# Perceiver layer on one core: the output projection of the cross attention moved from a stage of its own into the attention's units

## The chip, the cores and the metric

One Trainium2 chip, one of its cores. The metric is the device time of one launch in microseconds, median of several runs; the profile is of one further execution. All arithmetic is float32, done on TensorE in passes of the type float32r.

## What is computed

The whole layer is three residual steps on x (256 rows of 1024): cross attention over 4096 context rows and the 256 latent rows, causal self attention, and a linear layer with adapters. The part that changes is the last line of the first step:

```
x = x + xattn(layernorm(x), ctx)          # this step
x = x + attn(layernorm(x))
x = x + ffn(layernorm(x))

xattn: q = rms_norm(latents @ Wq)  (32 heads of 128)
       k = rms_norm(kv @ Wk), v = kv @ Wv   (8 heads, kv = context and latents, 4352 rows)
       out = softmax(q k^T / sqrt(128)) v
       return out @ Wo                      # 4096 x 1024 weights
```

## The kernel before, in words

Every float32 operand of a large product is split in a high and a low part of type float32r: the high part is a copy by ScalarE (ACT), the low part a subtraction by VectorE (DVE) or GpSimd (POOL). A product is three matmuls, high x high, high x low, low x high (PASSES).

The program is a row of blocks. Each engine has its own instruction list in a block, hand-ordered, and the engines meet at a block's end. The blocks are: `project_inputs` (keys, queries and values, stored to HBM), `cross_attention`, `project_attention`, `self_attention`, `feed_forward`.

**cross_attention.** The work is 16 units of two heads (u = 0 to 15; two units share keys and values), each of 17 steps (s = 0 to 16) of two key tiles. PE's order in a step (L1219 to L1230) is: `scores(u, s, 0)` (three matmuls and the spread maxima, L1175 and L1185), a place 0, `scores(u, s, 1)` (three), a place 1, then the weighting of the values of two steps before in halves of three matmuls (`weigh_values`, L1202), with a place 2 between the halves. The places (`SLOTS`, L921 to L941) take single matmuls of other work, in the spare banks 6 and 7 in turn: 34 of them compute the products from which DVE takes the row maxima of the *next* unit (L179, L187); "shift" spreads those maxima over a bank (L1185, copied by L1305); "sum" at (2, 2) and "spread" at (4, 2) finish the *previous* unit's normalisation (L971, L985, L989, L977, L995). In unit 15 there is no next unit, so the places stay empty but for sum and spread.

For each step DVE subtracts the maxima in one bank (`less_maxima`, L1316), ACT takes the exponential (L1247), copies the probabilities for the sums (L1260) and writes their high part (L1267), DVE writes the low part (L1321), POOL adds the copies (L1132). Scores rotate through the banks 0 to 4, so PE waits for the low part of two steps before. Near a unit's end, in step 15, `minus_maxima` (L193, L196) builds the diagonal of the next unit's maxima. SyncE (SP) issues all DMAs: keys, queries and values of coming units.

A unit's output is copied from PSUM (L982), normed, split in two parts by POOL (L1001, L1003) and stored to `o_scratch` in HBM (`store`, L1008).

**The projection.** `Projection` works in groups of two heads: `load_weights` (L256, 1 MB), `load_outputs` (L260, 512 KB, back from `o_scratch`), `high` (L266), `low` (L270), `product` (L250, six matmuls). The first groups are projected within unit 15: weights split by ACT and DVE at `SPLIT_AT`, products at `PRODUCT_AT` and behind the last pairs. To give ACT room for it, in unit 15 DVE makes the copies of the probabilities (`last_copy`, L1335), and ACT makes none. The rest is `project_attention` (L1455), a loop over pairs of groups, with everything accumulated in four banks over all 16 groups; beside it the pieces 0 to 5 of the self attention's weights (`load_piece`, L1441; `high_piece`, L1447; `low_piece`, L1451), 128 x 1536 each, are loaded into one buffer and split. Its end adds the four banks to x (L1560) and norms the rows of tile 0 (`layer_norm_tile`, L102 to L113).

**self_attention** starts with the transposes of the normed rows (L1645), their high and low parts (L1789, L1859), and the products with the 8 weight pieces (L1680): per row tile t, 8 pieces of 9 matmuls. Tile 1 is normed by DVE meanwhile and transposed before piece 4 of tile 0's products.

Of the kernel before, what the change touches and what calls it, by code (L numbers as in the profile page):

```python
# [30 lines left out]
P = 128  # L31
# [41 lines left out]
class Core:  # L73


    def __init__(self, nc, stack):
        self.nc, self.stack = nc, stack
        self.psum = stack.enter_context(nc.psum_tensor("psum", [P, 8, BANK], F32))
        self.ident = self.sbuf("ident", [P, P])
        self.ones = self.sbuf("ones", [P, P])  # L80
        self.minus_half = self.sbuf("minus_half", [P, P])[:, 0:KV_HEADS]
        self.x = self.sbuf("x_rows", [P, ROW_TILES, HID])
# [39 lines left out]
PROJECTION_WORDS = 4 * UNIT_HEADS * HID + 2 * UNIT_HEADS * 2 * ROWS  # L122
# [3 lines left out]
MAX_WORDS = 2 * UNIT_TILES * P + P  # L126
# [4 lines left out]
class Shared:  # L131
# [4 lines left out]

    def __init__(self, core, stack):
        self.core, self.ps = core, core.psum
        keysT_even = core.sbuf("keysT_hi0", [P, KEYS], F32R, stack=stack)
        core.sbuf("place_of_projection", [P, PROJECTION_WORDS], stack=stack)  # L140
        self.keysT_lo = core.sbuf("keysT_lo", [P, KEYS], F32R, stack=stack)
        self.queries = core.sbuf("queries", [P, 3, 2, BANK], F32R, stack=stack)
# [3 lines left out]
        self.minus_max = maxima[:, :, MAX_CHUNKS + 1, :]  # L146
        self.keysT_hi = [keysT_even, core.sbuf("keysT_hi1", [P, KEYS], F32R, stack=stack)]
# [6 lines left out]
        self.s_ost = core.sem("x_o_stored")  # L154
# [43 lines left out]

    def load_values(self, eng, v_scratch, j, at, loaded):
        eng.dma_start(self.values[:, at, :, :].bitcast(F32), v_scratch[j, :, at, :, :]).then_inc(loaded, 16)  # L200
# [23 lines left out]
class Projection:  # L224
# [3 lines left out]
    HEADS = 2  # L228

    def __init__(self, core, wo, o_scratch, stack):  # L230
        self.wo, self.o_scratch = wo.rearrange("(h p) n -> p h n", p=P), o_scratch
        self.w_raw = core.sbuf("wo_raw", [P, 2, self.HEADS, HID], stack=stack)
        core.sbuf("rest_of_even_keys", [P, KEYS - 2 * self.HEADS * HID], stack=stack)
        self.w_part = [core.sbuf(f"wo_part{n}", [P, 2, self.HEADS, HID], F32R, stack=stack) for n in range(2)]
        self.outT = core.sbuf("oT_parts", [P, 2, self.HEADS, 2, ROWS], F32R, stack=stack)
        self.s_w = [core.sem(f"p_w_loaded{n}") for n in range(2)]
        self.s_o = [core.sem(f"p_o_loaded{n}") for n in range(2)]
        self.s_whi = core.sem("p_w_hi")
        self.s_wlo = core.sem("p_w_lo")
        self.s_mm = core.sem("p_products")  # L240

    def banks(self, t):

        return slice(6, 8) if t == 0 else slice(0, 2)

    def product(self, eng, ps, par, t, g, start, stop):

        for n, (s, m) in enumerate(PASSES):
            for half, bank in enumerate(((6, 7), (0, 1))[t]):
                mm = eng.matmul(ps[:, bank, :], self.outT[:, par, g, s, t * P:(t + 1) * P],  # L250
                                self.w_part[m][:, par, g, half * BANK:(half + 1) * BANK],
                                start=(start and n == 0), stop=(stop and n == 2))
        return mm

    def load_weights(self, eng, i, par):
        eng.dma_start(self.w_raw[:, par, :, :],  # L256
                      self.wo[:, bass.ds((2 * i + par) * self.HEADS, self.HEADS), :]).then_inc(self.s_w[par], 16)

    def load_outputs(self, eng, i, par):
        eng.dma_start(self.outT[:, par, :, :, :].bitcast(F32),  # L260
                      self.o_scratch[:, bass.ds((2 * i + par) * self.HEADS, self.HEADS), :, :]).then_inc(self.s_o[par], 16)

    def high(self, eng, i, par, g):

        eng.wait_ge(self.s_w[par], 16 * (i + 1))
        eng.activation(self.w_part[0][:, par, g, :], self.w_raw[:, par, g, :], ACT.Copy).then_inc(self.s_whi, 1)  # L266

    def low(self, eng, i, par, g):
        eng.wait_ge(self.s_whi, (2 * i + par) * self.HEADS + g + 1)
        eng.tensor_tensor(self.w_part[1][:, par, g, :], self.w_raw[:, par, g, :],  # L270
                          self.w_part[0][:, par, g, :].bitcast(F32), ALU.subtract).then_inc(self.s_wlo, 1)


def project_inputs(core, a, own, shared, q_scratch, k_scratch, v_scratch):
# [14 lines left out]
    wq_first = core.sbuf("wq_part0_first", [P, HALF_TILES, KV], F32R, stack=own)  # L289
    core.sbuf("rest_of_even_keys_place", [P, KEYS - HALF_TILES * KV], stack=own)  # L290
    w_part = [core.sbuf("wkv_part0", [P, HID_TILES, KV], F32R, stack=own)]
    rows = core.sbuf("key_rows", [P, 2, HID], stack=own)
    wq_rest = [core.sbuf(f"wq_part{n}_{name}", [P, HALF_TILES, KV], F32R, stack=own)
               for n, name in ((0, "last"), (1, "first"), (1, "last"))]
    q_part = [core.sbuf(f"q_part{n}", [P, 2, GROUP, ROWS], F32R, stack=own) for n in range(2)]
    w_raw = core.sbuf("w_raw", [P, 2, KV], stack=own)
    v_out = core.sbuf("v_out", [P, 2, KV], stack=own)
    w_part.append(core.sbuf("wkv_part1", [P, HID_TILES, KV], F32R, stack=own))
# [620 lines left out]


def slot_numbers():  # L921

# [1353 lines left out]
```

## Time and profile before

| | us |
|---|---|
| median of 3 runs | 2189.09 (2188.06 to 2189.57) |
| the profiled execution, its own time | 2190.21 |
| its span | 2188.4 |
| PE busy | 2109.7, 96% |
| DVE busy | 1413.4, 65% |
| ACT busy | 1153.1, 53% |
| POOL busy | 761.8, 35% |

The span is the time between the first and last instruction that the profiler saw; 1.8 us lie around it. PE's matmuls overlap at their ends, so the start of one to the start of the next is its price, not its duration. "Idle before" in a timeline stands in brackets, with the instruction that ended it. The granted clock is 1.00 where TensorE ran at 2.4 GHz throughout and 0.5 where at 1.2 GHz.

### The profile page before, as it was taken

What the parts mean: (1) busy time and instruction counts of PE and PEld (TensorE: products, weight loads), DVE (VectorE), ACT (ScalarE), POOL (GpSimd) and SP (SyncE); (2) the same over time, 40 slices, a digit from 0 to 9 for tenths busy, and PEclk for the clock granted to TensorE, in tenths of its full rate; (3) what the DMA queues carried; (4) which work ended last, traced back from release to release, by engine and by line L of the source; (5) the groups of instructions that cost most, each with busy time, mean ns of one, the idle gap of its engine ahead of it and who ended that gap; (6) DMA issues with size and microseconds to landing.
All of it is one profiled execution on the core that took longest, in us unless ns stands there. A gap on an engine that the chain in (4) does not pass through costs nothing. (4 is left out here: it accounts for less than half of the span.)

```text
span 2188.4 us, 25972 instructions
## 1 busy us (share of the span) xinstructions
PE 2109.7 (96%) x9766; PEld 1721.1 (79%) x9766; DVE 1413.4 (65%) x1834; ACT 1153.1 (53%) x1451; POOL 761.8 (35%) x364
## 2 busy tenths in 40 slices
PE   7999999999999999999999999999999997898789
PEld 6888888888888888788888888888888875676567
DVE  5344344584233222699999999999999986454754
ACT  3222223362111111588888888888888884242642
POOL 1111111110000000366767767677667765300000
PEclk9999999999999999999999999999999998999799
DMA  5444444686454544304040222213040301292232
GB/s 173 135 142 122 139 135 153 202 301 220 144 195 145 165 146 131 142 10 183 20 183 20 102 91 85 118 47 156 10 183 20 141 40 68 75 335 101 89 62 96
DMA packets 174966, 274.98 MB, mean 126 GB/s; under 512 B 24560, under 2 KB 131312, under 8 KB 169744
## 3 DMA queue, kind: packets, MB, share of 16 engines
q1 hardware_dynamic: 174864, 273.62, 36.6%
q8 instruction: 64, 1.05, 0.2%
q14 instruction: 38, 0.31, 0.0%
HBM read 184.47 MB, written 89.13 MB: 125 GB/s over the span
## 5 line engine op out<-in xcount | busy, mean ns | idle before, releaser
L1132 POOL TENSOR_TENSOR probs_sums<-probs_sums,probs_copies 128x1024 f32<-128x1024 f32 x256 | 621.6, 2428 | 694.3 <-ACT probs_copies L1260 652.0
L520 PE MATMUL psum<-wkv_part,key_rowsT_part 128*128 128x512 f32 x3264 | 758.1, 391 | 11.3 <-DVE wkv_part L753 11.3
L520 PEld LDWEIGHTS psum<-wkv_part,key_rowsT_part 128*128 128x128 f32 x3264 | 611.9, 188 | 137.8 <-issue 10.1
L1202 PE MATMUL psum<-probs_part,values 128*128 128x512 f32 x1632 | 439.2, 395 | 0.6 <-DVE probs_part L1321 0.6
L187 DVE TENSOR_REDUCE maxima<-psum 128x1 f32<-128x512 f32 (+1 forms) x544 | 367.4, 686 | 55.2 <-PE psum L179 54.2
L1247 ACT ACTIVATE psum<-psum 128x1024 f32<-128x1024 f32 x326 | 277.8, 867 | 179.7 <-DVE psum L1316 179.7
L1202 PEld LDWEIGHTS psum<-probs_part,values 128*128 128x128 f32 x1632 | 305.0, 188 | 71.0 <-issue 7.8
L1175 PE MATMUL psum<-queries,keysT_hi 128*128 128x512 f32 x1088 | 338.8, 393 | 11.1 <-DVE probs_copies L1335 8.7
L1321 DVE TENSOR_TENSOR probs_part<-psum,probs_part 128x1024 fp32r<-128x1024 f32 x326 | 334.0, 1038 | 2.5 <-ACT probs_part L1267 1.7
L1267 ACT ACTIVATE probs_part<-psum 128x1024 fp32r<-128x1024 f32 x326 | 281.5, 885 | 0.4
L1260 ACT ACTIVATE probs_copies<-psum 128x1024 f32<-128x1024 f32 (+1 forms) x288 | 249.5, 884 | 7.7
L1175 PEld LDWEIGHTS psum<-queries,keysT_hi 128*128 128x128 f32 x1088 | 203.3, 189 | 55.7 <-issue 13.5
L496 POOL TENSOR_TENSOR rms_small<-rms_small,minus_half 128x8 f32<-128x8 f32 x42 | 68.9, 1640 | 438.6 <-DVE rms_small L788 438.6
L179 PE MATMUL psum<-keysT_hi,queries 128*128 128x512 f32 (+1 forms) x576 | 215.7, 384 | 0.0
L1175 PE MATMUL psum<-queries,keysT_lo 128*128 128x512 f32 x544 | 213.4, 392 | 0.0
L1316 DVE TENSOR_TENSOR psum<-psum,minus_max_rows 128x512 f32<-128x512 f32 x272 | 190.2, 699 | 30.7 <-PE psum L1175 30.5
L669 ACT ACTIVATE squares<-psum 128x1024 f32<-128x1024 f32 x42 | 43.0, 1024 | 295.5 <-PE psum L520 280.9
L784 DVE TENSOR_REDUCE rms_small<-squares 128x8 f32<-128x1024 f32 x42 | 51.2, 1219 | 194.3 <-ACT squares L669 194.3
L179 PEld LDWEIGHTS psum<-keysT_hi,queries 128*128 128x128 f32 x576 | 108.3, 188 | 31.6 <-DVE maxima L187 10.3
L1175 PEld LDWEIGHTS psum<-queries,keysT_lo 128*128 128x128 f32 x544 | 102.7, 189 | 22.2
L250 PE MATMUL psum<-wo_part,oT_parts 128*128 128x512 f32 x384 | 96.7, 410 | 21.8 <-DVE wo_part L270 11.8
L1185 PE MATMUL psum<-minus_max_diagonal,ones_f32r 128*128 128x512 f32 x288 | 112.8, 392 | 3.5 <-ACT ones_f32r L1270 3.5
(168 smaller groups left out, 1727.6 us busy)
## 6 DMA issues: line engine op xcount, KB each, us to landing
k_scratch<-q_part SPq DMA_DIRECT2D x68, 512.0 KB, 4.3
key_rows<-in_ctxT SPq DMA_DIRECT2D x64, 512.0 KB, 5.5
keysT_hi<-k_scratch SPq DMA_DIRECT2D x8, 2176.0 KB, 11.1
v_scratch<-w_raw SPq DMA_DIRECT2D x17, 1024.0 KB, 5.1
v_scratch<-v_out SPq DMA_DIRECT2D x17, 1024.0 KB, 5.1
values<-v_scratch SPq DMA_DIRECT2D x8, 2048.0 KB, 8.8
wo_raw<-in_Wo SPq DMA_DIRECT2D x16, 1024.0 KB, 6.9
values<-v_scratch SPq DMA_DIRECT2D x7, 2304.0 KB, 8.2
```

The lines of the kernel that those rows point to most:

```text
L179: mm = eng.matmul(self.ps[:, bank, at], self.queries[:, u % 3, 0, c * P:(c + 1) * P], self.keysT_hi[u // 2 % 2][:, chunk * BANK:chunk * BA ...
L187: return eng.tensor_reduce(self.peaks[:, u % 2, c:c + count, chunk], self.ps[:, bank, :].rearrange("p (c n) -> p c n", c=count), AX.X, ALU ...
L520: mm = eng.matmul(ps[:, bank + half, :], rowsT[s][:, par, k, :], w_part[m][:, k, half * BANK:(half + 1) * BANK], start=(k == 0 and n == 0) ...
L1132: eng.tensor_tensor(sums[:, u % 2, :, :], sums[:, u % 2, :, :], copies[:, adds(u, s) % 2, :, :], ALU.add).then_inc(s_add, 1)
L1175: mm = eng.matmul(ps[:, bank, :], (keysT_hi[u // 2 % 2], keysT_lo)[k][:, at], queries[:, u % 3, q, :], start=(i == 0), stop=(t == 1 and i ...
L1185: return eng.matmul(ps[:, bank, :], ones_r[:, :], spike[:, u % 2, :, :].rearrange("p c n -> p (c n)"), start=start, stop=True)
L1202: mm = eng.matmul(ps[:, O_BANK, :], values[:, 2 * s + t, v, :], probs[p][:, n % 3, t, :], start=(s == 0 and t == 0 and i == 0), stop=(s == ...
L1247: ins = eng.activation(ps[:, banks, :], ps[:, banks, :], ACT.Exp)
L1260: ins = eng.activation(target[:, tiles, :], ps[:, banks, :], ACT.Copy)
L1267: ins = eng.activation(probs[0][:, n % 3, tiles, :], ps[:, banks, :], ACT.Copy)
L1316: eng.tensor_tensor(ps[:, bank, :], ps[:, bank, :], minus_rows[:, u % 2, :], ALU.add).then_inc(s_less, 1)
L1321: ins = eng.tensor_tensor(probs[1][:, n % 3, tiles, :], ps[:, banks, :], probs[0][:, n % 3, tiles, :].bitcast(F32), ALU.subtract)
```

## The change

The block `project_attention` is gone, with `o_scratch` and all stores and loads of outputs. A unit's split outputs stay in `o_part` (two buffers, by parity). Its two heads' weights are loaded at the unit's start into one buffer (`wo_raw`), split in four halves of a head's rows (128 x 512) by ACT in steps 5, 7, 9, 11 and by POOL in steps 8, 10, 12, 14, and multiplied in the next unit at four new places of six matmuls, (9, 2), (11, 2), (13, 2), (15, 2). DVE adds each bank of sums to the rows of x. Units 14 and 15 are projected behind the attention's last pairs, in the banks 6, 7, 3 and 4. In unit 15 ACT makes the copies, as in the other units. The first four pieces of the self attention's weights are loaded in unit 15 into a ring of four buffers; pieces 4 to 7 are loaded, and all low parts but the first made, in `self_attention`, that of piece 4 by POOL. The copy of the ones to float32r and the first spreading of maxima move from the head of `cross_attention` into `project_inputs`. Buffers are placed anew; the arithmetic of the remaining parts is unchanged.

```diff
+OUT_AT = [(s, 2) for s in (9, 11, 13, 15)]
+OUT_HIGH_AT, OUT_LOW_AT = {5: 0, 7: 1, 9: 2, 11: 3}, {8: 0, 10: 1, 12: 2, 14: 3}
...
+            if u < UNITS - 1:
+                work.update({at: ("out", k) for k, at in enumerate(OUT_AT)})
...
 sync, cross_attention:
             shared.load_late_values(eng, v_scratch, 0)
+            out.load_weights(eng, 0)
...
-                if u == UNITS - 2:
-                    project_weights(0)
-                    project_weights(1)
-                outputs.store(eng, u - 1)
+                out.load_weights(eng, u)
...
+            for k in range(then.RING):
+                then.load_piece(eng, a, k)
+            eng.wait_ge(s_s, PAIRS)
+            then.load_tables(eng, a)
...
 gpsimd:
+                        wait_projected(eng, u - 3)
                         outputs.split(eng, u - 1)
+                    if s in OUT_LOW_AT:
+                        out.low(eng, u, OUT_LOW_AT[s])
...
 tensor:
+            def project(u, t, half, bank, start=True, stop=True):
+                eng.wait_ge(outputs.s_olo, u + 1)
+                eng.wait_ge(out.s_wlo, out.PIECES * (u + 1))
+                for n, (s, m) in enumerate(PASSES):
+                    for g in range(UNIT_HEADS):
+                        mm = eng.matmul(ps[:, bank, :], outputs.o_part[:, u % 2, g, s, t * P:(t + 1) * P],
+                                        out.w_part[m][:, u % 2, g, half * BANK:(half + 1) * BANK],
...
             weigh_values(PAIRS - 2, 1)
-            project(1, 0, 0)
-            project(1, 0, 1).then_inc(out.s_mm, 1)
-            project(1, 1, 0)
+            eng.wait_ge(s_used, len(SLOTS))
+            for half in range(2):
+                project(LAST - 1, 0, half, ROW_BANKS[0] + half, True, False)
             weigh_values(PAIRS - 1, 0)
             weigh_values(PAIRS - 1, 1)
-            project(1, 1, 1).then_inc(out.s_mm, 1)
+            for half in range(2):
+                project(LAST - 1, 1, half, ROW_BANKS[1] + half, True, False)
+            outputs.sum_keys(eng)
+            outputs.spread_sums(eng)
+            for t in range(ROW_TILES):
+                for half in range(2):
+                    mm = project(LAST, t, half, ROW_BANKS[t] + half, False, True)
+                mm.then_inc(out.s_mm, 1)
...
 scalar:
                     exponential(n)
-                    if u < LAST:
-                        copy(u, s)
-                    elif s in SPLIT_AT:
-                        c, g = SPLIT_AT[s]
-                        out.high(eng, c // 2, c % 2, g)
+                    copy(u, s)
                     high_probs(n)
+                    if s in OUT_HIGH_AT:
+                        if OUT_HIGH_AT[s] == 0:
+                            wait_projected(eng, u - 2)
+                        out.high(eng, u, OUT_HIGH_AT[s])
+            eng.wait_ge(s_pv, PAIRS)
+            then.high_piece(eng, 0)
+            outputs.high_output(eng)
+            for k in range(1, then.RING):
+                then.high_piece(eng, k)
...
 vector:
+                elif kind == "out":
+                    at = slice(k % 2 * BANK, (k % 2 + 1) * BANK)
+                    ins = eng.tensor_tensor(core.x[:, k // 2, at], ps[:, bank, :], core.x[:, k // 2, at], ALU.add)
...
             low_probs(PAIRS - 1)
+            outputs.take_output(eng, LAST)
+            outputs.invert_sums(eng)
+            outputs.norm_output(eng)
+            outputs.low_output(eng)
+            then.low_piece(eng, 0)
+            then.add_projected(eng, out, 0)
+            layer_norm_tile(eng, core.x, then.normed, then.stats, then.mv, 0, then.s_ln, then.s_var, then.s_rstd)
...
 self_attention, sync:
+            for k in range(own.RING, HID_TILES):
+                own.load_piece(eng, a, k)
 gpsimd:
+            own.low_piece(eng, own.POOL_PIECE)
 scalar:
-            for t in range(ROW_TILES):
-                high(t, t + 1, 6)
-                own.high_piece(eng, own.BESIDE + t)
+            own.high_piece(eng, 4)
+            high(0, 1, 6)
+            own.high_piece(eng, 5)
+            own.high_piece(eng, 6)
+            high(1, 2, 6)
+            own.high_piece(eng, 7)
 vector:
+            own.low_piece(eng, 1)
+            low(0, 1, 6)
+            own.low_piece(eng, 2)
+            own.low_piece(eng, 3)
+            own.add_projected(eng, out, 1)
+            layer_norm_tile(eng, core.x, normed, stats, mv, 1, s_ln, s_var, s_rstd)
+            own.low_piece(eng, 5)
+            own.low_piece(eng, 6)
+            low(1, 2, 6)
+            own.low_piece(eng, 7)
```

## Rows read from the trace of the kernel before

**Rows 1.** The page, busy time: us, share of the span, instructions

```profile
PE 2109.7 (96%) x9766; PEld 1721.1 (79%) x9766; DVE 1413.4 (65%) x1834; ACT 1153.1 (53%) x1451; POOL 761.8 (35%) x364
```

**Rows 2.** Windows: us, busy (count) PE, PEld, DVE, ACT, POOL, then PEclk, DMA, GB/s

```profile
893.00:1796.40 903.40, 901.85 (x3999) 735.28 (x4000) 839.02 (x1171) 759.39 (x916) 625.84 (x281) 1.00 0.24 93
1796.40:1887.35 90.95, 72.02 (x287) 55.00 (x287) 61.64 (x68) 40.70 (x47) 49.75 (x22) 0.92 0.13 46
1887.35:1994.50 107.15, 87.69 (x360) 69.22 (x359) 51.67 (x47) 39.24 (x36) 3.25 (x4) 0.93 0.66 239
```

**Rows 3.** PE's timeline, unit 15 to self attention: start, us, operation, count, [idle before]

```profile
1796.45 0.62 PE L1175 MATMUL psum<-queries,keysT_hi 128*128 128x512 f32 x2
...
1799.39 0.61 PE L1175 MATMUL psum<-queries,keysT_hi 128*128 128x512 f32 x2
...
1843.17 2.90 PE L250 MATMUL psum<-wo_part,oT_parts 128*128 128x512 f32 x6 [8.79 <-issue]
...
1848.85 1.64 PE L1202 MATMUL psum<-probs_part,values 128*128 128x512 f32 x6
...
1892.02 7.33 PE L250 MATMUL psum<-wo_part,oT_parts 128*128 128x512 f32 x24 [3.31 <-DVE wo_part L270]
1899.19 0.95 PE L971 MATMUL psum<-ones,key_sums 128*128 128x1 f32 x8
...
1905.58 1.02 PE L977 MATMUL psum<-inverse_sums_diagonal,ones 128*128 128x512 f32 x2
...
1994.52 10.67 PE L1680 MATMUL psum<-a_w_part,a_xnT_part 128*128 128x512 f32 x36 [2.37 <-DVE a_xnT_part L1859]
```

**Rows 4.** Waits in the attention, 893 to 1887: total us, times, longest

```profile
PE psum L1175 <- DVE probs_copies L1335: 8.7, 8, 2.8
```

**Rows 5.** PE's timeline in unit 13, six matmuls and what follows them

```profile
1718.11 1.52 PE L1202 MATMUL psum<-probs_part,values 128*128 128x512 f32 x6
1719.47 0.61 PE L1175 MATMUL psum<-queries,keysT_hi 128*128 128x512 f32 x2
```

**Rows 6.** DVE's timeline, ends of the units 13 and 14

```profile
1731.74 0.70 DVE L1316 TENSOR_TENSOR psum<-psum,minus_max_rows 128x512 f32<-128x512 f32 x1
...
1733.72 0.69 DVE L196 TENSOR_TENSOR minus_max_diagonal<-ident,maxima 128x512 fp32r<-128x512 f32 x1
...
1736.63 0.68 DVE L1305 COPY minus_max_rows<-psum 128x512 f32<-128x512 f32 x1
...
1796.97 0.68 DVE L1305 COPY minus_max_rows<-psum 128x512 f32<-128x512 f32 x1
```

**Rows 7.** ACT's timeline, step 5 of unit 12, exponential and high part

```profile
1637.26 1.01 ACT L1247 ACTIVATE psum<-psum 128x1024 f32<-128x1024 f32 x1 [1.32 <-DVE psum L1316]
...
1639.22 1.02 ACT L1267 ACTIVATE probs_part<-psum 128x1024 fp32r<-128x1024 f32 x1
```

**Rows 8.** POOL's timeline, the addition of step 14 of unit 12

```profile
1670.93 2.42 POOL L1132 TENSOR_TENSOR probs_sums<-probs_sums,probs_copies 128x1024 f32<-128x1024 f32 x1 [0.88 <-ACT probs_copies L1260]
```

**Rows 9.** SP's issue of values, unit 12; landing of values (L200), of weights (L256)

```profile
1622.65 0.33 SPq L200 DMA_DIRECT2D values<-v_scratch  x1
...
DMA to landing us min/median/max: 4.2/8.6/10.3
...
DMA to landing us min/median/max: 4.7/6.9/11.5
```

**Rows 10.** DVE's sum for tile 0, and PE's transposes behind the block's end

```profile
1984.29 1.22 DVE L1560 TENSOR_TENSOR x_rows<-psum,x_rows 128x1024 f32<-128x1024 f32 x1
...
1990.20 1.94 PE L1645 MATMUL psum<-ident,a_xn 128*128 128x128 f32 x8 [4.10 <-PEq L1466]
```

**Rows 11.** DMA issues, 1990 to 2030: engine, KB each, median us to landing

```profile
a_w_raw<-in_wv SPq DMA_DIRECT2D x1, 128.0 KB, 3.2
```

**Rows 12.** POOL's and DVE's timelines in step 2 of unit 15

```profile
1808.30 2.39 POOL L1132 TENSOR_TENSOR probs_sums<-probs_sums,probs_copies 128x1024 f32<-128x1024 f32 x1 [6.58 <-DVE probs_copies L1335]
...
1808.35 2.89 DVE L989 TENSOR_TENSOR inverse_sums_diagonal<-ident,inverse_sums 128x512 f32<-128x512 f32 x1
```

More of the change, by code:

```diff
@@ L224 @@
 class Projection:
[L228 to L237, printed above, removed]
+    PIECES = 2 * UNIT_HEADS
@@ L242, in banks @@
[L242 to L271, printed above, removed]
+        self.s_mm = core.sem("p_last_products")
+        self.s_xd = core.sem("p_x_sums")
+    def piece(self, tile, n):
+        return tile[:, n // 2, n % 2 * BANK:(n % 2 + 1) * BANK]
+    def load_weights(self, eng, u):
+        wait(eng, self.s_wlo, self.PIECES * u)
+        eng.dma_start(self.w_raw[:, :, :], self.wo[:, u * UNIT_HEADS:(u + 1) * UNIT_HEADS, :]).then_inc(self.s_w, 16)
@@ new lines, in high, with low @@
+    def high(self, eng, u, n):
+        eng.wait_ge(self.s_w, 16 * (u + 1))
+        eng.activation(self.piece(self.w_part[0][:, u % 2, :, :], n), self.piece(self.w_raw, n),
+                       ACT.Copy).then_inc(self.s_whi, 1)
+    def low(self, eng, u, n):
+        eng.wait_ge(self.s_whi, self.PIECES * u + n + 1)
+        eng.tensor_tensor(self.piece(self.w_part[1][:, u % 2, :, :], n), self.piece(self.w_raw, n),
+                          self.piece(self.w_part[0][:, u % 2, :, :], n).bitcast(F32), ALU.subtract).then_inc(self.s_wlo, 1)
@@ L305, in project_inputs @@
     weights = core.sbuf("norm_weights", [P, 4], stack=own)
+    core.sbuf("rest_of_projection", [P, 172], stack=own)
+    wq_rest.append(wq_half(1, "first"))
+    k_out = core.sbuf("k_out", [P, 2, KV], stack=own)
+    rows = core.sbuf("key_rows", [P, 2, HID], stack=own)
+    q_part = [core.sbuf(f"q_part{n}", [P, 2, GROUP, ROWS], F32R, stack=own) for n in range(2)]
+    wq_rest.append(wq_half(1, "last"))
+    v_out = core.sbuf("v_out", [P, 2, KV], stack=own)
+    w_raw = core.sbuf("w_raw", [P, 2, KV], stack=own)
+    w_part.append(core.sbuf("wkv_part1", [P, HID_TILES, KV], F32R, stack=own))
+    rowsT = [core.sbuf(f"key_rowsT_part{n}", [P, 2, HID_TILES, P], F32R, stack=own) for n in range(2)]
     s_const = core.sem("i_ident_loaded")
@@ L707, in _ @@
             key_squares(0, 0)
+            eng.wait_ge(s_fill, 2)
+            eng.activation(core.ones_r[:, :], core.ones[:, :], ACT.Copy).then_inc(s_ones, 1)
             high(1, 0)
@@ L981, in take_output @@
         eng.wait_ge(self.s_pv, STEPS * (u + 1))
+        wait(eng, self.s_olo, u)
         eng.tensor_copy(self.o_raw[:, :], self.ps[:, self.O_BANK, :]).then_inc(self.s_oc, 1)
@@ L1025, in norm_output, with high_output, low_output, cross_attention @@
         self.norm(eng, UNITS - 1, self.LAST_SPREAD_BANK).then_inc(self.s_lnorm, 1)
-    def split_output(self, eng, u):
+    def high_output(self, eng):
+        u = UNITS - 1
         eng.wait_ge(self.s_lnorm, 1)
-        self.split(eng, u)
-def cross_attention(core, shared, out, own, q_scratch, k_scratch, v_scratch, o_scratch):
+        eng.activation(self.o_part[:, u % 2, :, 0, :], self.rows(), ACT.Copy).then_inc(self.s_ohi, 1)
+    def low_output(self, eng):
+        self.low(eng, UNITS - 1)
+def cross_attention(core, a, shared, out, then, own, q_scratch, k_scratch, v_scratch):
     nc, ps = core.nc, core.psum
@@ L1422, in __init__ @@
         self.stepT = core.sbuf("a_step_outT", [P, 2, P], stack=stack)
-        self.small = core.sbuf("a_small", [P, ROW_TILES * KV_HEADS, 4, GROUP], stack=stack)
-        self.s_w = core.sem("a_qkv_weights_loaded")
+        self.s_w = [core.sem(f"a_qkv_weights_loaded{n}") for n in range(self.RING)]
         self.s_whi = core.sem("a_qkv_weights_hi")
         self.s_wlo = core.sem("a_qkv_weights_lo")
-        self.piece = self.w_raw[:, :, :].rearrange("p two n -> p (two n)")[:, 0:QKV].unsqueeze(1)
+        self.s_wlop = core.sem("a_qkv_weights_lo_by_pool")
         self.s_x = core.sem("a_tables_loaded")
@@ L1568, in self_attention, with add_projected @@
-def self_attention(core, a, own, adapters):
+        eng.tensor_tensor(self.w_part[1][:, k, :], self.ring[:, k % self.RING, :], self.w_part[0][:, k, :].bitcast(F32),
+                          ALU.subtract).then_inc(self.s_wlop if k == self.POOL_PIECE else self.s_wlo, 1)
+    def add_projected(self, eng, out, t):
+        eng.wait_ge(out.s_mm, t + 1)
+        x, bank = self.core.x[:, t, :].rearrange("p (b n) -> p b n", n=BANK), (6, 3)[t]
+        eng.tensor_tensor(x, self.core.psum[:, bank:bank + 2, :], x, ALU.add).then_inc(out.s_xd, 1)
+        eng.wait_ge(out.s_xd, t + 1)
@@ L1573, in self_attention @@
+def self_attention(core, a, own, out, adapters):
     nc, ps = core.nc, core.psum
@@ L2218, in perceiver_layer @@
         with ExitStack() as place:
-            projection = Projection(core, a["Wo"], o_scratch, place)
+            projection = Projection(core, a["Wo"], place)
+        with ExitStack() as place:
+            buffers = SelfBuffers(core, place)
         with ExitStack() as place:
```

318 lines of the change are left out of this document (91 added, 227 removed).

## The prediction

> **What bounds the kernel now.** I read the busy table of the page first, then the windows by stage, then PE's timeline with its waits, and last the other engines around the places that change. PE is busy 96% of the span [rows 1], so the question is where the missing part lies. By stage [rows 2], units 0 to 14 of the attention keep PE busy 901.9 of 903.4 us at a granted clock of 1.00. The last unit, 15, has 72.0 of 91.0 us at 0.92, and the stretch from its last weighting to the first product of the self attention 87.7 of 107.2 us at 0.93. So a matmul in units 1 to 14 is paid at PE's best price, and one in the last 198.1 us before the self attention (1796.45 to 1994.52) stands in a stretch full of holes. The reader is to see these in [rows 3, 4]: eight waits of unit 15 for DVE's copies of the probabilities (L1335), 8.7 us together, the longest 2.8; 8.79 us ahead of the first projection product, whose outputs come back from HBM behind a store of unit 14; 3.31 us for split weights behind the block's end. After the long hole 13 matmuls take 5.68 us (1843.17 to 1848.85), 0.44 each, the 1.2 GHz level.
>
> Price of a matmul at the upper level: six take 1.36 us, 0.2267 each [rows 5]. A unit lasts 60.34 us (L1305, 1736.63 to 1796.97) [rows 6].
>
> **The change, part by part.**
>
> *Projection in units 1 to 14.* Four places of 6 matmuls a unit, 336 of the 384 of L250; the other 48 stay behind unit 15. 336 x 0.2267 = **76.2 us**, all on the path, as PE has no idle time there. For this to be the whole cost the others must keep up. DVE gains four sums, PSUM plus x, the form of L1316, 0.70 us [rows 6]: 2.8 us in a unit that grows by 5.4. ACT gains four halves of a weight, about 0.6 us each; exponential to the end of the high part takes it 2.98 of the 3.4 us of a step [rows 7], with a half 3.6. Steps 5 and 7 overrun by 0.2, which the idle 0.4 of the next takes up. POOL gains four 512-wide subtractions; an addition of 1024 takes 2.42 us, so some 1.3 each, at steps 8 to 14 where 1.0 us is idle in each step and every second step is a long one [rows 8]. Weight loads stay 16 of 1 MB, now one a unit; 16 stores and 16 loads of outputs (512 KB each) go, and no wait of PE is left on them. In an even unit SP issues the weights behind 2 MB of values, at 1622.65 in unit 12, which land 8.6 us later (median; 10.3 at most); 4.7 to 6.9 us behind that is 1636 to 1638 [rows 9], and ACT asks for them when it has done the sixth step, at 1640.2 [rows 7]: no wait, with 2 us to spare. Queued behind that wait of ACT is the next exponential. The sums and the split cost nothing as long as these margins hold; the rivals say what if not.
>
> *Unit 15.* DVE's copies go back to ACT. PE has 13 matmuls a step, 2.94 us, as its first step shows [rows 3]; ACT 3.0, and 0.6 more at four steps. The ring of score banks closes in two steps: subtraction 0.70, ACT's three passes 2.98, low part about 1.2, three matmuls 0.9, semaphores about 0.4: 6.2, 3.1 a step. With the halves I take 3.15; bounds 2.94 (PE alone) and 3.9 (no better than the mean now, with its products taken out). From the unit's start, S: last scores end at S + 16 x 3.15 + 1.8 + 0.5 (sums, spreading) = S + 52.7. Then 12 weightings, 12 products of unit 14 (they hide the last passes), 6 weightings, 12 products: 42 x 0.2267, to S + 62.2.
>
> *The tail of unit 15's own output* is a chain: sums 0.95, spreading 1.02 [rows 3], between them reciprocal and diagonal 0.95, then norm 0.75, ACT's high part 0.7, low part 0.7, semaphores 0.4: S + 67.7. Its first 12 products at the mean of the 24 behind the 3.31 us hole, 7.33 / 24 = 0.305: S + 71.4. DVE's sum for tile 0 to PE's transposes took 5.91 us, of them 1.14 for the sum of tile 1, which moves behind them [rows 10]: 4.8, S + 76.2. (Reciprocal, norm and parts are costed by the 512-wide operations of rows 6.)
>
> *Start of the self attention.* New: ACT stands first on weight piece 4, whose three DMAs SP issues only in this block, and the high part of the turned rows, until now right behind the 1.94 us of transposes, is queued behind it. The three issues, at 0.33 and more each [rows 9], bring the last one about 1.1 us behind the first, and it lands 3.2 us later [rows 11]: 4.3; bounds 3.2 and 6. Piece 1.5, then 4.32 - 1.94 = 2.38 from the high part to the first product [rows 3, 10]: **S + 84.4**. PE waits about 3.9 us longer here than now. The norm of tile 1 goes behind two low pieces and a sum on DVE (1.8 + 1.8 + 1.2) and ends about S + 94; the first half of PE's products ends about S + 95: hidden, with 1 us of cover. If the cover is gone, PE's second transposes are late by as much.
>
> *Start of the attention.* The copy of the ones and the first spreading leave the head of the block for the input stage: -0.7 us there, about +0.2 in the stage that takes them.
>
> **Sum.** 76.2 - 0.5 + 84.4 - 198.1 = **-38.0 us**. The profiled execution took 2190.2 us (1.8 around its span of 2188.4) and would become 2152.2; the median of the runs is 1.1 lower, 2189.1, and becomes **2151 us**.
>
> **A rule weighed.** The diagonal of the inverse sums (L989, both inputs in SBUF) took 2.89 us when POOL's addition had started 0.05 us ahead of it; the same form at L196 takes 0.69 [rows 6, 12]. The Trainium skill, "SBUF — State Buffer", section "SBUF: two separate sides", calls the port pair that VectorE and GpSimd share "an exclusive lock, not a bandwidth split"; the one that comes second stands for the other's whole instruction. By that rule, with which the trace agrees at this row, four more POOL operations a unit can catch what was never caught; rival A prices it from rows.
>
> **Rivals.**
>
> A. *DVE is caught by POOL at each unit's end.* L196 now runs in the gap between two additions: it starts at 1733.72, one unit earlier 1673.38, and POOL's addition ends at 1673.35 [rows 6, 8]. After the change DVE first stands for the product at (15, 2), and comes to L196 5.0 us into the step, while POOL's fourth subtraction runs from about 3.9 to 5.2. If DVE gets in next, this costs 0.3 us, hidden. If POOL's next addition, ready at 4.9, goes first, L196 ends at 8.4; PE, who needs it at 6.9, waits, and the next subtraction is 2 us late: 1.6 us x 14 = 23, **2174**. For it: the order in rows 12. Against: there DVE came second, here it already stands. 0.15.
>
> B. *Unit 15 stays slow*, at 3.9 us a step: 16 x 0.75 = 12 us, **2163**. For it: ACT gets three passes and weights. Against: the first step at 2.94. 0.10.
>
> C. *Slower: late weights in even units.* Place: ACT's wait ahead of its sixth exponential. At the latest landing on record, 11.5 us [rows 9], behind values at 10.3, unit 12's weights come at 1644.4, 4.3 us late; PE stops and returns at the lower level, 13 matmuls at 0.44, 2.7 us. Seven even units x 7.0 = 49, minus 38: **2200**. It turns the change at 5.4 us a unit. Against: the median has 2 us to spare. 0.03.
>
> D. *One of the four places a unit makes PE wait* as it did for DVE's copies: (8.7 - 2.8) / 7 = 0.84 us [rows 4], 14 x 0.84 = 12, **2163**. Against: the banks alternate and DVE has 0.7 us free in the long steps. 0.07.
>
> **How the numbers follow.** The forecast has 0.65. Its own range: a pace of 2.94 gives -3.3, no wait for piece 4 -3.9, together 2144; a landing at 6 and a pace of 3.4 give +5.7, 2157. B and D lie at 2163, A at 2174, so 2144 to 2175 leaves out C and edges of the rest. About 0.2% (4.4 us) is what a measurement of this kernel can tell from no change. Faster by more: the forecast, A, B and D, less 0.04 for two of them together: 0.93. Within it 0.03. Slower: C and 0.01 for what I don't see: 0.04.
>
> **What would show it.** Units 1 to 14 of 65.8 us with PE above 99%. L196 near 0.7 us and no wait of PE on it, else A. Unit 15 from its first score to its last weighting in 60 us, else B. ACT idle on a DMA of the self attention's weights ahead of the turned rows, about 4 us. The first product of the self attention 36 to 40 us earlier than 1994.5. The forecast is wrong if PE idles over 5 us in units 1 to 14.

## The result, and the profile after

| | before | after |
|---|---|---|
| median of 4 runs, us | 2189.1 (2188.06 to 2189.57) | 2170.22 (2170.05 to 2172.36) |
| the profiled execution's span, us | 2188.4 | 2168.4 |

The ratio is 0.9919 (95% interval 0.9905 to 0.9934): faster by 18.9 us, where 38 were forecast. The time lies in the stated range, between the forecast and the rival at 2174; no rival of the prediction describes where it went, though.

First the windows of the kernel after, cut where those of before were cut (columns as in [rows 2]):

```profile
100.00:400.00 300.00, 300.00 (x1411) 246.38 (x1410) 128.04 (x131) 76.83 (x79) 40.25 (x26) 1.00 0.44 135
...
908.90:1887.25 978.35, 977.59 (x4334) 798.51 (x4335) 873.86 (x1226) 787.77 (x976) 706.40 (x341) 1.00 0.24 92
1887.25:1974.78 87.53, 73.87 (x311) 57.12 (x309) 47.92 (x59) 64.28 (x75) 53.55 (x28) 0.93 0.18 67
1974.78:2168.40 193.62, 168.20 (x1086) 130.95 (x1086) 111.14 (x182) 83.79 (x221) 13.86 (x10) 0.92 0.28 84
```

The second line is units 0 to 14 with the new projection in them: 978.35 us with 0.8 us of PE idle, against 903.40 [rows 2]. The third is unit 15 and everything up to the first product of the self attention: 87.53, against 198.1. The last has not moved: from that product to the end 193.62 us, before 2188.4 - 1994.52 = 193.88. So far the change does what was forecast. What the reader should stumble on is where the second line begins. The cross attention starts at 908.95 us; before, it started at 892.85:

```profile
883.62 22.17 PE L519 MATMUL psum<-wkv_part,key_rowsT_part 128*128 128x512 f32 x95
908.95 0.70 PE L1180 MATMUL psum<-queries,keysT_hi 128*128 128x512 f32 x2 [3.16 <-PEq L368]
```

(PE's timeline of the kernel after.) The same place in the kernel before, whose 95 products take 21.69 us:

```profile
867.66 21.69 PE L520 MATMUL psum<-wkv_part,key_rowsT_part 128*128 128x512 f32 x95
892.85 0.50 PE L1185 MATMUL psum<-minus_max_diagonal,ones_f32r 128*128 128x512 f32 x1 [3.49 <-ACT ones_f32r L1270]
```

PE had been just as busy there, at a clock of 1.00, and no wait was added: what differs is that each product of context rows and key and value weights takes longer. The groups by line, first after, then before (busy us, mean ns of one | idle before):

```profile
L519 PE MATMUL psum<-wkv_part,key_rowsT_part 128*128 128x512 f32 x3264 | 773.0, 395 | 10.4 <-DVE wkv_part L758 10.4
```

```profile
L520 PE MATMUL psum<-wkv_part,key_rowsT_part 128*128 128x512 f32 x3264 | 758.1, 391 | 11.3 <-DVE wkv_part L753 11.3
```

The mean duration, 395 against 391 ns, understates it, since matmuls overlap. From one start to the next it is 231.4 ns after and 226.7 before, averaged over the starts between 540 and 880 us, where hardly anything else runs on PE; 4.7 ns on 3264 of them are 15.3 us.

The books, in spans, each stage against the same stage before: input stage +16.1, units 0 to 14 +74.7 (forecast 76.2 - 0.7, as the copy of the ones and the spreading left the head), unit 15 to the first self attention product 87.5 - 198.1 (forecast 84.4 - 198.1), the rest -0.3. The sum is -20.1 with these rounded terms; the spans differ by 20.0.

In the code of these products nothing differs but the place of the buffers in SBUF. A product takes its stationary operand from the turned rows (`key_rowsT_part`, 128 x 128) and its moving operand, 512 columns, from the weights (`wkv_part`). This is where each operand starts within a partition, as the built programs have it (bytes; the weights' two parts, and the high part of the turned rows; its low part lies 8192 behind):

```
             wkv_part0        wkv_part1        key_rowsT_part0
before        43648            166528           199296
 mod 256      128              128              128
after         59520            179264           212032
 mod 256      128               64               64
```

### The profile page after: what moved, and what is told of

It reads as the page before. It is cut to its first block and busy times, and to the rows that moved or that the text cites. A ratio compares the mean times of both kernels' runs of the same rounds, so it can differ in the third digit from the quotient of the medians.

```text
span 2168.4 us, 25910 instructions
## 1 busy us (share of the span) xinstructions
PE 2115.0 (98%) x9766; PEld 1716.4 (79%) x9766; DVE 1390.9 (64%) x1838; ACT 1167.1 (54%) x1504; POOL 844.2 (39%) x427
## 5 line engine op out<-in xcount | busy, mean ns | idle before, releaser
L519 PE MATMUL psum<-wkv_part,key_rowsT_part 128*128 128x512 f32 x3264 | 773.0, 395 | 10.4 <-DVE wkv_part L758 10.4
L1203 PE MATMUL psum<-probs_part,values 128*128 128x512 f32 x1632 | 447.1, 395 | 0.7 <-DVE probs_part L1333 0.7
L189 DVE TENSOR_REDUCE maxima<-psum 128x1 f32<-128x512 f32 (+1 forms) x544 | 367.3, 685 | 91.5 <-PE psum L181 91.4
L1266 ACT ACTIVATE probs_copies<-psum 128x1024 f32<-128x1024 f32 (+1 forms) x307 | 266.2, 884 | 8.2
L832 DVE TENSOR_TENSOR v_out<-psum,v_out 128x1024 fp32r<-128x1024 f32 x17 | 20.8, 1225 | 142.2 <-ACT v_out L700 142.2
```

Of the source, the lines that this page charges most:

```text
L189: return eng.tensor_reduce(self.peaks[:, u % 2, c:c + count, chunk], self.ps[:, bank, :].rearrange("p (c n) -> p c n", c=count), AX.X, ALU ...
L519: mm = eng.matmul(ps[:, bank + half, :], rowsT[s][:, par, k, :], w_part[m][:, k, half * BANK:(half + 1) * BANK], start=(k == 0 and n == 0) ...
L1203: mm = eng.matmul(ps[:, O_BANK, :], values[:, 2 * s + t, v, :], probs[p][:, n % 3, t, :], start=(s == 0 and t == 0 and i == 0), stop=(s == ...
L1266: ins = eng.activation(target[:, tiles, :], ps[:, banks, :], ACT.Copy)
```

## The experiments

**1. Placement, on the kernel after.** The theory: the shifted operands alone cost the 16 us. The rival: something that the change moved into the input stage does it, or the placement of other buffers.

```diff
-    core.sbuf("rest_of_projection", [P, 172], stack=own)
+    core.sbuf("rest_of_projection", [P, 188], stack=own)
```

The tile is a spacer that nothing uses; 16 elements more move all that lies behind it by 64 B.

> The changed kernel with 16 words more in the spare tile rest_of_projection, so that the parts of the turned rows and of the key and value weights behind it start 64 bytes further on, on the same class of addresses (a multiple of 128 bytes, 128 above a multiple of 512) as in the kernel before. Theory P (placement: operands of the input stage's matmuls that start 64 bytes off a multiple of 128 cost about 5 ns a matmul): the interval of two matmuls of L519 goes from 0.2315 back to 0.2267 us, the attention starts near 892.5 us instead of 909, and the time falls by 16 us, to about 2154. Rival Q (the two instructions that came into the input stage, or another order of its instructions, hold PE back): nothing changes, 2170.

Measured: 2155.1 (2153.23 to 2156.89), ratio to before 0.9858 (0.9842 to 0.9875). On another chip, once more:

> The padded changed kernel again, beside the one with the rows first, so that the two are timed on one chip. Expected as before: 2155, 31 us below the kernel before, matmuls of the input stage at 391 ns mean duration. If the placement theory were wrong and the first run of it an accident, it would be near 2170.

Measured: 2154.03 (2152.68 to 2155.85), ratio 0.9846 (0.9832 to 0.9859). The group's row and the attention's start are those of the kernel before:

```profile
L519 PE MATMUL psum<-wkv_part,key_rowsT_part 128*128 128x512 f32 x3264 | 757.6, 391 | 11.5 <-DVE wkv_part L758 11.5
```

```profile
892.98 0.70 PE L1180 MATMUL psum<-queries,keysT_hi 128*128 128x512 f32 x2 [3.15 <-PEq L368]
...
1871.23 0.61 PE L1180 MATMUL psum<-queries,keysT_hi 128*128 128x512 f32 x2
```

(Both are of the second run's trace.) From there to unit 15 978.25 us, and 87.52 more to the first product of the self attention at 1958.75: all as in the kernel after. The attention starts 16.0 us earlier than in the kernel after and 0.1 us later than in the kernel before, so the placement is 16.0 of the 16.1 us. The medians give a little less: 31.5 and 33.6 us below the kernel before on the same chip, where the kernel after was 18.9 below it, so 12.6 and 14.7 us come from the padding.

**2. Which distance?** The kernel before was shifted in its turn, with spacers at different places. Each kernel has one or two lines more, of this form (16 elements are 64 B):

```diff
+    core.sbuf("shift_rows", [P, 16], stack=own)
     rowsT = [core.sbuf(f"key_rowsT_part{n}", [P, 2, HID_TILES, P], F32R, stack=own) for n in range(2)]
```

64 B ahead of the turned rows:

> The kernel before, with 64 bytes inserted ahead of the two parts of the turned rows (rowsT, the stationary operand of L520) and nothing else. P with the stationary operand as the cause: median interval of L520 about 0.2315 us, the attention starts near 909 instead of 893, 2205 us. P with the moving operand (the weights' low part) as the cause: nothing changes here, 2189. Q: nothing changes, 2189.

64 B ahead of the weights' second part, and 64 more (as a second spacer) behind it, so that the rows move by 128:

> The kernel before, with 64 bytes inserted ahead of the low part of the key and value weights (wkv_part1, a moving operand of one matmul in three) and 64 behind it, so that rowsT stays on a multiple of 128 bytes. P with the moving operand: the interval rises for one matmul in three or for all, the attention starts 5 to 16 us later. P with the stationary operand, and Q: nothing changes, 2189.

64 B ahead of the weights' second part alone, so that it and the rows move together:

> The kernel before with 64 B ahead of the second weight part and of everything behind it: weights' low part and turned rows both start 64 B off a multiple of 128, as in the changed kernel, the weights' high part does not. Theory (each operand's own address counts): the input stage takes 15 to 20 us longer, 2203 to 2208, L521 at a mean duration of 395 to 397 ns. Rival (only the distance between the two operands counts, so that moving both by the same 64 B restores most matmuls): two of the three products of a step have one operand off and one not or both off by the same; the one with both off would be at the old price, so 2196 to 2200.

128 B ahead of the rows:

> Control: the kernel before with 128 B ahead of the turned rows, so that they move but stay at a multiple of 128. Theory (64 B off a multiple of 128 is what costs): no change, 2187 to 2190, L520 at a mean duration of 391 ns. Rival (any move from the address found by tuning costs, or 256 or 512 B boundaries count): 2195 to 2209.

The last expectation, of no change, fell: 2206.87. So it is not a multiple of 128 that is free. That also takes its meaning from the run with the weights 64 B and the rows 128 B further on (2204.9): its expectation held the rows for unmoved, and a move of the rows by 128 B costs as much by itself. With both moved by 64 B it was 2205.17, as the theory of each operand's own address had it; the rival, in which only the distance counts, was put at 2196 to 2200, since it left the product with both operands off at its old price. What is left is a larger period, and the question whether an operand's own address counts or the distance of two. In the shifted kernels the rows' own address and their distance to the weights had moved together; a spacer ahead of the kernel's very first buffer parts the two:

> The kernel before with 64 B ahead of the very first buffer, so that every buffer of the kernel lies 64 B further on, and the distances between them stay. Theory R (what counts is the distance of the stationary rows to the moving weights, and it is free at a multiple of 512): no change, 2186 to 2190, matmuls of the input stage 391 ns. Theory A (each operand's own address counts, and only 128 beyond a multiple of 512 is free): the input stage slower by 16 us or more, and the attention's and the self attention's matmuls with it, 2205 and above.

> Control: 64 B behind the turned rows, so that only the squares, the small buffers and the key rows to be stored move. Both theories about operands: no change, 2186 to 2190. Rival (another engine's buffer is what costs, since those behind the rows moved in all shifted kernels): 2200 and above.

> 256 B ahead of the turned rows. Shifts of 64 and of 128 B measured 233.2 and 232.3 ns from one matmul's start to the next, against 226.7. Theory R or A with a period of 512: slower, 2203 to 2209, L520 at 395 to 397 ns mean duration. With a period of 256: no change, 2186 to 2190.

> 512 B ahead of the turned rows. A period of 512 in either theory: no change, 2186 to 2190. Rival (any move of the rows costs, for instance against a boundary of 1024 B or more): 2200 and above.

All results, with the distance of the turned rows to each part of the weights, modulo 256 B (two products in three use part 0, one uses part 1), the mean from start to start, 540 to 880 us, and the median of the kernel before on the same chip. The interval is worked out from the starts of the single matmuls in the trace. The shifted kernels were run once each; those above 226.7 ns lie 17 to 23 us above the kernel before on the same chip, whose own runs reach from 2185.0 to 2190.4.

```
kernel            to part 0  to part 1   ns start to start   us        before
before                0          0           226.7           2189.1    
after                64          0           231.4           2170.2    2189.1
after, padded         0          0           226.7           2154.0    2187.6
rows +64             64         64           233.2           2209.1    2186.6
weights +64, rows +128  128     64           231.7           2204.9    2186.6
both +64             64          0           231.3           2205.2    2187.6
rows +128           128        128           232.4           2206.9    2187.6
everything +64        0          0           226.7           2189.2    2188.9
behind rows +64       0          0           226.7           2188.2    2188.9
rows +256             0          0           226.7           2186.6    2188.9
rows +512             0          0           226.7           2187.0    2188.9
```

The same is to be seen with the eye in PE's timeline, in any group of 24 products that ends with one for the maxima. Before, everything +64 and rows +256, near 703 us:

```profile
702.81 5.60 PE L520 MATMUL psum<-wkv_part,key_rowsT_part 128*128 128x512 f32 x24
708.25 0.39 PE L179 MATMUL psum<-keysT_hi,queries 128*128 128x512 f32 x1
```

```profile
702.42 5.60 PE L521 MATMUL psum<-wkv_part,key_rowsT_part 128*128 128x512 f32 x24
```

```profile
701.54 5.60 PE L521 MATMUL psum<-wkv_part,key_rowsT_part 128*128 128x512 f32 x24
```

Rows +64, both +64, rows +128, and the kernel after:

```profile
702.14 5.76 PE L521 MATMUL psum<-wkv_part,key_rowsT_part 128*128 128x512 f32 x24
```

```profile
703.44 5.71 PE L521 MATMUL psum<-wkv_part,key_rowsT_part 128*128 128x512 f32 x24
```

```profile
704.94 5.74 PE L521 MATMUL psum<-wkv_part,key_rowsT_part 128*128 128x512 f32 x24
```

```profile
703.30 5.71 PE L519 MATMUL psum<-wkv_part,key_rowsT_part 128*128 128x512 f32 x24
708.85 0.39 PE L181 MATMUL psum<-keysT_hi,queries 128*128 128x512 f32 x1
```

From the group's start to the next product: 708.25 - 702.81 = 5.44 before, 708.85 - 703.30 = 5.55 after; 0.11 x 136 groups is 15 us.

What follows: the distance counts, not the address (everything +64 costs nothing), and it is free at a multiple of 256 (rows +256), not of 128. With 64 B behind the rows nothing is lost, so it is none of the buffers behind them, which moved in every shifted kernel. The kernel before with both +64 has the changed kernel's distances, and its price: 231.3 against 231.4 ns.

How the price spreads over the products is less plain. With both +64, two distances in three are off by 64; if each product off cost what it does in rows +64, 6.5 ns, and the others nothing, the mean would be 226.7 + 2/3 x 6.5 = 231.0, and 231.3 was measured. But the mean hides something. The starts of the single matmuls, sorted by product (high x high, high rows x low weights, low rows x high weights), are 233.3, 230.9 and 230.0 ns apart with both +64, and 231.0, 231.4 and 231.4 in the kernel after. The middle product has a distance of 0 in both kernels and is nowhere near 226.7. So a product at a good distance is slow as well when its neighbours are off, which is why the rival's 2196 to 2200 was too low although its theory holds; of the kernels tried, only those with every distance at a multiple of 256 run at 226.7. For weights +64, rows +128 the sum gives 226.7 + 2/3 x 5.7 + 1/3 x 6.5 = 232.7, measured 231.7: it doesn't add up there at all. Why the distance matters was not tried.

**3. The projection's price.** One product of six is left at each place. The kernel leaves out 280 of the 336 products in the units.

```diff
-                    mm = project(u - 1, k // 2, k % 2, bank)
+                    eng.wait_ge(outputs.s_olo, u)
+                    eng.wait_ge(out.s_wlo, out.PIECES * u)
+                    mm = eng.matmul(ps[:, bank, :], outputs.o_part[:, (u - 1) % 2, 0, 0, k // 2 * P:(k // 2 + 1) * P],
+                                    out.w_part[0][:, (u - 1) % 2, 0, k % 2 * BANK:(k % 2 + 1) * BANK],
+                                    start=True, stop=True)
```

> The changed kernel with one matmul instead of six at each of the 56 places of the output projection; it leaves out 280 of the 336 products of the units, so its output is not the reference's. If PE alone sets the pace of the units (the term of the forecast), a unit falls from 65.7 us by 20 x 0.2267 = 4.5 to 61.1, the time by 63.5, to about 2107. If ACT, DVE or POOL set a part of it (rival: the weights' halves and the sums hold PE back), it falls by less, at 1 us a unit by 49, to 2121, and waits of PE for them show in the units.

Measured once: 2112.65, with a span 57.7 us shorter than after; 63.5 were expected, and 49 by the rival. Copies of the maxima, unit 1 and unit 15, in this kernel and in the kernel after (min/median/max, start of the first and last):

```profile
L206 DVE COPY minus_max_rows<-psum x1: 675/675/675, 968.3 to 968.3; 128x512 f32<-128x512 f32 x1
...
L206 DVE COPY minus_max_rows<-psum x16: 672/674/684, 763.9 to 1831.4; 128x512 f32<-128x512 f32 x16
```

```profile
L206 DVE COPY minus_max_rows<-psum x1: 673/673/673, 968.2 to 968.2; 128x512 f32<-128x512 f32 x1
...
L206 DVE COPY minus_max_rows<-psum x16: 673/681/684, 764.6 to 1887.6; 128x512 f32<-128x512 f32 x16
```

A unit is 863.1 / 14 = 61.65 us here and 919.4 / 14 = 65.67 there. The 20 products that are gone in a unit would be 4.53 at the upper level, and 4.02 came back: with them gone, 0.5 us of a unit is held by something else, so PE alone sets the pace only nearly. PE's matmuls show no wait for it; what grows is the wait of its weight loads for DVE's maxima (L189), 87 times and 19.3 us in all here, 44 times and 10.0 us in the kernel after. That this is the 0.5 us is not shown. With all its products a unit is 5.33 us longer than before (65.67 - 60.34) for 24 products of 5.44: their price is hardly softened by slack.

**4. The wait for weight piece 4.** On the kernel after, ScalarE waits 11.6 us for that piece. PE has turned the rows at 1967.49 (1966.43 + 1.06), so for the last 3.6 us of the wait, and for the 1.5 us of the piece itself, they stand ready for it:

```profile
1971.07 1.48 ACT L1461 ACTIVATE a_w_part<-a_w_ring 128x1536 fp32r<-128x1536 f32 x1 [11.61 <-DMA a_w_ring<-in_wv]
1972.46 1.01 ACT L1697 ACTIVATE a_xnT_part<-psum 128x1024 fp32r<-128x1024 f32 x1
```

The two are put the other way round, with the padding of the first experiment (a kernel meant to beat both):

```diff
-            own.high_piece(eng, 4)
             high(0, 1, 6)
+            own.high_piece(eng, 4)
             own.high_piece(eng, 5)
```

> The changed kernel with two edits: the buffers of the input stage 64 B further on (as in the padded kernel of the first experiment), and, on ScalarE at the start of the self attention, the high part of the turned rows ahead of weight piece 4. Theory (the wait for piece 4 is a cost of its own on the path): the high part of the rows starts at the end of PE's 1.94 us of transposes, 4.1 us earlier than now (1972.46 against 1968.37), the first product of the self attention starts 3.8 to 4.3 us earlier, and so does the end: 4 us below the padded kernel run beside it, 2151. Rival 1: the gain is given back later, since weight piece 4 is then split behind the rows and the second row tile's norm and transposes have only about 1 us of cover: first product 4 us earlier, time 0 to 2 us lower. Rival 2: PE's first product is held by VectorE's low parts, not by ScalarE: first product at most 1 us earlier.

Measured, five runs beside the padded kernel: 2149.57 (2148.23 to 2150.5) against 2154.03, ratio to before 0.9825 (0.9811 to 0.9838). The ranges of the two kernels' runs don't touch. PE's timeline, rows first, then the padded kernel:

```profile
1950.41 1.07 PE L1553 MATMUL psum<-ident,a_xn 128*128 128x128 f32 x8 [2.07 <-PEq L1092]
1953.85 10.90 PE L1588 MATMUL psum<-a_w_part,a_xnT_part 128*128 128x512 f32 x36 [2.37 <-DVE a_xnT_part L1770]
1964.59 1.03 PE L1553 MATMUL psum<-ident,a_xn 128*128 128x128 f32 x8
```

```profile
1950.40 1.06 PE L1553 MATMUL psum<-ident,a_xn 128*128 128x128 f32 x8 [1.97 <-PEq L1092]
1958.75 3.78 PE L1588 MATMUL psum<-a_w_part,a_xnT_part 128*128 128x512 f32 x8 [7.28 <-DVE a_xnT_part L1770]
```

The transposes start at the same time; the first product comes 4.9 us earlier. That is more than the 3.8 to 4.3 expected, since the expectation took the transposes at the 1.94 us that they had before the change, and here they take 1.07 at a clock of 1.00. In the trace of the padded kernel's first run the first product comes 8.04 us behind the start of the transposes, not 8.35, so the gain is 4.6 to 4.9. 4.2 of it reach the end of the span, and 4.5 the median: the 36 products take 10.90 us here and 10.31 in the padded kernel, the first 5.2 us at a clock of 0.50 against 0.62, and the second transposes follow them without idle time. The theory holds. The second rival falls; of the first, a loss behind, only some 0.7 us came true, by the clock and not by the norm. This kernel is the fastest of the study, 38.1 us below the kernel before.

## Why the prediction was wrong

**The step that failed** is the one that was not in the sum: "Buffers are placed anew" stood in the description of the change, and the input stage was costed at its old price, with +0.2 us for the spreading moved into it. The attention started 16.1 us later instead: 16.0 of it is the distance of the turned rows to the weights' high part, 64 B off a multiple of 256, and 0.1 is left when the padding puts it right. So a term of 16 us was put at nothing, without a reason. Nor did any of the prediction's signs watch that stage: PE idled no longer there than before (10.4 us against 11.3 ahead of these products) and was only slower, and the sign of being wrong, over 5 us of idle time in units 1 to 14, stayed silent (0.8 us from the attention's start to unit 15). The first product of the self attention came 19.7 us earlier, not 36 to 40. Without the misplacement, in the padded kernel, the change is worth 31.5 and 33.6 us by the medians of two chips (2186.6 - 2155.1, 2187.6 - 2154.0), and 36.1 by the spans of one profile each (2188.4 - 2152.3), near the 38.0 of the forecast.

**Projection in the units.** Forecast 336 x 0.2267 = 76.2; measured +74.7 from the attention's start to unit 15. Of the difference about 0.3 is the spreading that left the head, and 0.8 the idle time that PE lost (1.55 us in [rows 2], 0.76 after). A unit takes 65.67 us; 65.8 was expected. Rivals A, C and D had places where PE would wait. These are all waits of PE's matmuls in the attention, in the kernel after (total us, times, longest; the first is the block's start):

```profile
PE psum L1180 <- PEq L368: 3.2, 1, 3.2
...
PE psum L1180 <- DVE probs_part L1333: 0.6, 1, 0.6
...
PE psum L202 <- DVE minus_max_diagonal L198: 0.2, 1, 0.2
```

Rival A's instruction, L198 after, takes 1.66 us once, at the end of unit 0, and 0.69 to 0.85 otherwise, and PE feels 0.2 us of it in all:

```profile
L198 DVE TENSOR_TENSOR minus_max_diagonal<-ident,maxima x16: 693/744/1661, 754.4 to 1884.4; 128x512 fp32r<-128x512 f32 x16
```

The weights land later than forecast, at 8.8 us in the median and 13.6 at most, and nobody waited: rival C's premise came half true, its place did not bite.

**Unit 15.** Forecast 3.15 us a step, measured 3.22, so B falls as well. The last weighting starts at S + 59.5 (S is the start of the unit, 1887.25) and the products behind it end at S + 63.6; forecast S + 62.2.

**The tail**, PE's timeline of the kernel after:

```profile
1946.79 1.52 PE L1203 MATMUL psum<-probs_part,values 128*128 128x512 f32 x6
1948.15 2.88 PE L1214 MATMUL psum<-wo_part,o_part 128*128 128x512 f32 x12
1950.88 0.94 PE L983 MATMUL psum<-ones,key_sums 128*128 128x1 f32 x8
1952.82 1.12 PE L989 MATMUL psum<-inverse_sums_diagonal,ones 128*128 128x512 f32 x2 [1.00 <-DVE inverse_sums_diagonal L1002]
1956.12 8.36 PE L1214 MATMUL psum<-wo_part,o_part 128*128 128x512 f32 x24 [2.17 <-DVE o_part L1014]
1966.43 1.06 PE L1553 MATMUL psum<-ident,a_xn 128*128 128x128 f32 x8 [1.95 <-PEq L1092]
1974.78 10.34 PE L1588 MATMUL psum<-a_w_part,a_xnT_part 128*128 128x512 f32 x36 [7.28 <-DVE a_xnT_part L1770]
```

The chain from the first line of sums to the 24 products takes 5.24 us, forecast 5.5. Then the second miss, of a term's size: the 12 products of tile 0 were costed at 0.305 us, the mean of 24 behind a hole of 3.3 us, hence S + 71.4. After holes of 1.00 and 2.17 us they ran at half the clock:

```profile
1956.12:1961.64 5.52, 5.52 (x13) 4.41 (x14) 1.61 (x1) 3.34 (x3) 0.00 (x0) 0.50 0.00 0
1961.64:1964.48 2.84, 2.84 (x12) 1.98 (x11) 2.73 (x5) 0.00 (x0) 0.00 (x0) 0.98 0.00 0
```

(Windows, kernel after: 0.50 is the 1.2 GHz level, in the first 5.5 us; the rest of the 24 are at the upper one.) A mean over 24 hides that the longer ones come first, and it was the first 12 for which DVE waited, until S + 74.4. The size of this miss is not steady: in the trace of the padded kernel's first run the same stretch took 4.44 us at a clock of 0.66, not 5.52. From that sum to the transposes 4.79 us passed, forecast 4.8. From the transposes to the first product 8.35, forecast 8.2. ScalarE's wait for piece 4 was in the sum at 3.9 us of PE's time; experiment 4 gave back 4.9, as PE's transposes were 0.9 shorter than the sum had them, while the piece landed 4.6 us behind their start, forecast 4.3.

**The rule weighed.** The new POOL piece shows VectorE held up by GpSimd once more: two low parts on DVE take 3.42 us in the kernel with the rows first, where POOL's piece starts near their end, and 4.72 in the kernel after, where they start with 1.44 us of it still to run (POOL's timeline, then DVE's). The low part of the rows, which reads PSUM and one tile in SBUF, ran wholly beside that piece and took 1.23 us, with the rows first 1.22:

```profile
1972.63 3.45 POOL L1465 TENSOR_TENSOR a_w_part<-a_w_ring,a_w_part 128x1536 fp32r<-128x1536 f32 x1 [7.36 <-ACT a_w_part L1461]
```

```profile
1973.49 1.23 DVE L1770 TENSOR_TENSOR a_xnT_part<-psum,a_xnT_part 128x1024 fp32r<-128x1024 f32 x1 [5.30 <-ACT a_xnT_part L1697]
1974.64 4.72 DVE L1465 TENSOR_TENSOR a_w_part<-a_w_ring,a_w_part 128x1536 fp32r<-128x1536 f32 x2
```

By the Trainium skill, "SBUF — State Buffer", section "SBUF: two separate sides", whichever of a GpSimd operation and a VectorE operation with two inputs in SBUF starts first has the shared port pair for its whole instruction. The trace agrees: DVE's two low parts are 1.30 us longer where 1.44 us of POOL's were left. The 23 us that this was to cost in the units (rival A) did not come.

## What to carry to other kernels

A change that "places buffers anew" has a price in stages that it doesn't touch: compare the start of every stage, and the interval of its commonest matmul, before anything else. Where PE is the bound, with matmuls like these, keep the distance between every stationary and moving operand at a multiple of 256 B; here one unused tile did it. And when a few matmuls behind a hole stand on the path, price the first of them at the lower clock level, not at the mean of the group, and expect the price to differ by a microsecond from run to run (5.52 and 4.44 us for the same 12 here).

## What the runs showed of the hardware

A float32r matmul of 512 columns, one behind another at a granted clock of 1.00, starts every 226.7 ns when its stationary (128 x 128) and moving operands lie a multiple of 256 B apart in a partition. With all distances 64 B off it is 233.2 ns, with all 128 B off 232.4: 2.9% and 2.5% more. With two products in three 64 B off it is 231.3 to 231.4, and the third product, at a distance of 0, is slow too (231.4 in the kernel after). The address by itself costs nothing: 64 B more under all buffers left 226.7. Distances of 192 B, other operand sizes and types were not tried, and whether the load of the next stationary operand or the moving one is held up stays open.
